# Phase one of a time-mixing and mixture-of-experts kernel: another order within a block, and two small operations on other engines

## Chip, cores and metric

One core of a Trainium2 chip. The metric is the device time of one execution in microseconds, the median of several; a single execution recorded by the profiler gives the rows below.

## What is computed

A layer with two halves on 4 sequences of 1024 tokens and 256 channels, all in float32. The first half is linear attention with decay (16 heads of 16 channels, blocks of 64 in the reference), the second a mixture of 8 experts, two for each token, with a capacity.

```python
x = x + attention(layernorm(x))
x = x + experts(layernorm(x))
# attention: each token is mixed with the one before (four mixtures), then
r, k, v = xr @ Wr.T, xk @ Wk.T, xv @ Wv.T;  g = gelu(xg @ Wg.T)
y = (r @ k * Wmat) @ v + (r @ state) * wb;  state = ws * state + (k * wk) @ v
out = (norm_per_head(y) * ln_w + ln_b) * g @ Wo.T
# experts: softmax over 8, the best two, a slot by running count per sequence,
# tokens over the capacity (320) dropped; silu(h @ w1) * (h @ w3) @ w2, weighted
```

## The kernel before

Phase one (up to about 356 us) does the attention half, the routing, and the first part of the first expert; phase two does the experts. Only phase one is touched. It takes 4096 tokens in 16 blocks of 256 (two halves of 128). A loop counter c runs over the blocks, and each engine has its own list of steps for one c, written out by hand, with semaphores between engines; an engine works its list strictly in order. Steps of different blocks stand in one list: while TensorE does the projections of block c + 1, it does the head products of c, the output projection of c - 1, the second transposes of c - 2 and the counts of c - 3. Below, a step's name with c in brackets says which block it serves.

For one block: statistics (VectorE, `stats1`), the norm's scale (GpSimd, `norm1`), normed x (ScalarE, `normed1`), transposes on TensorE (`turn1`, line 1187), their copy xT (ScalarE, `turned1`, 725). VectorE forms the difference to the token before and three mixtures (`shifted`, `mixing`, 888 and 897), GpSimd the fourth (`mixed_g`, 541 and 543). TensorE projects r and k (`project_r`, `project_k`), g (`project_g`; all line 1150) and v (`project_v`, 1172). ScalarE copies r twice from its accumulator pA: the whole (`receptance`, 644) and in two copies masked by the parity of the head (649), k (`key`, 657), v (`value`, 695). GpSimd multiplies the copy of r by its decay (`decayed_r`, 532), VectorE the turned k (`decayed_k`, 907).

Then come the products of the heads, with parts of TensorE's array. `scores` (1215) are 32-row by 128 products, `mask_scores` (VectorE, 917) multiplies each of four groups of heads by its decay mask, `within` (1254) multiplies a group with v in 128-row by 32-column products, `outer` (1206) has the same shape, and `across` (1245) multiplies the state by the decayed r in 32 by 32 products. All other TensorE work is full width, 128 by 128. VectorE keeps the state (`state_a`, 924 and 928; `state_b`, 940).

After that: group norm (`square_y`, `group_sums` 1269, `group_var`, `group_rstd`, `spread` 1279, `normed_y` 956), gate (`scaled` 744, `gated` 574), output projection (`project_o`, 1290), residual (963), second norm, transposes (`turn2`, 1299), `logits` (1307), `logit_exp`, the best two (`best_two`, 986 to 997), `tally`, `count` on TensorE (1316 and 1317), `slots` (1013 to 1026, with the cast of slot numbers), and `scatter` on GpSimd (559 and 564): four indirect DMAs that write 256 rows to their slots.

Every fourth block ends a sequence; then `slots` has three small operations more (1017 to 1021). At the start, `decay_tables` (ScalarE) and `bonus` (VectorE, 865, in two parts around the first `decayed_k`) make the tables. The SP queue loads x, clears the slots (16 writes of 662 KB, once GpSimd has made the empty rows), writes each block's result (458), and issues the first three expert weights behind the outputs of blocks 2, 3 and 8 (453; 896 KB each). ScalarE and GpSimd split these into a high and a low part, one quarter a block (`weight_high` 718, `weight_low` 549). The last blocks share the lists with the first expert's early tiles (`early_...`).

Of the kernel before, what the change touches and what calls it, by code (L numbers as in the profile page):

```python
# [23 lines left out]
ALU = mybir.AluOpType  # L24
# [3 lines left out]
P = 128  # L28
# [3 lines left out]
N = C // H  # L32
# [228 lines left out]
def phase_a(nc, sb, ps, ctx, sem, ident, x, maa, decay_row, decay_ch, u_row, weights, lnw, lnb, gateT, disp, out,  # L261
# [79 lines left out]
    top = sb("top", [P, TPS, 8])  # L341
# [38 lines left out]
    kt_done, kdec_ready, kv_done, state_ready = sem("kt_done"), sem("kdec_ready"), sem("kv_done"), sem("state_ready")  # L380
    att_done = sem("att_done")
# [8 lines left out]
    count_done, slot_ready, sent = sem("count_done"), sem("slot_ready"), [sem(f"sent{k}") for k in range(2)]  # L390
# [35 lines left out]
    def on_sync(sp):  # L426
# [29 lines left out]
        for b in range(STEPS):  # L456
# [4 lines left out]
            if b in (2, 3, 8):  # L461
                first_weights((2, 3, 8).index(b))
# [8 lines left out]
    def on_gpsimd(pool):  # L471
# [108 lines left out]
        for c in range(-2, TAIL):  # L580
            if c == -1:
                tables()
            decayed_r(c)
            mixed_g(c)
            if c == 0:
                empty_rows()
            weight_low(c - PIECE0 - 1)
            scatter(c - 4)
            norm1(c + 2)
            norm2(c - 2)  # L590
            gated(c - 1)
            chain.reset()

        mixed_g(15)
        decayed_r(15)
        scatter(11)
        chain.reset()
        weight_low(10)
        norm2(13)
        gated(14)  # L600
        weight_low(11)
# [7 lines left out]
        early_index()  # L609
        scatter(14)  # L610
# [4 lines left out]
    def on_scalar(act):  # L615
# [24 lines left out]
        def receptance(b):  # L640
            if 0 <= b < STEPS:
                act.wait_ge(proj_done[0], b + 1)
                wait(act, rdec_ready, b)
                nc.scalar.copy(rT[:], pA[:]).then_inc(rT_ready, 1)
# [41 lines left out]

        def value(b):
# [32 lines left out]
        def turned1(b):  # L720
            if 0 <= b < STEPS:
# [3 lines left out]
                nc.scalar.copy(xT[b % 2][:, :, 1:], pX[:]).then_inc(xT_ready, 1)  # L725
                act.wait_ge(xT_ready, b + 1)
# [1220 lines left out]
```

## Time and profile before

| | |
|---|---|
| median of 3 executions | 900.86 us (900.44 to 902.57) |
| profiled execution | 901.32 us |
| its span, first to last instruction | 899.4 us |
| TensorE busy | 846.6 us, 94% |
| VectorE, ScalarE, GpSimd busy | 486.9, 460.6, 458.8 us |

PE is TensorE's matrix multiplication, PEld its weight load, DVE VectorE, ACT ScalarE, POOL GpSimd, SPq the queue of SyncE. The span holds everything between the first and the last instruction; the profiled execution's time has some 2 us around it. Matmuls overlap, so a group's time is read from its start to the start of the next one.

### The profile page before, as it was taken

How to read it: one execution, taken by the hardware profiler on the slowest of the kernel's cores; microseconds unless marked ns; L12 is line 12 of the kernel's file. 1: busy time of each engine (PE TensorE's matmuls, PEld its weight loads, DVE VectorE, ACT ScalarE, POOL GpSimd, SP SyncE). 2: the span in 40 equal slices, each digit the busy share in tenths (PEclk: the TensorE clock that was granted, in tenths of full speed). 3: DMA queues.
4: the chain of work that ended last, by engine and by line, in shares of the span. 5: the costliest groups of instructions: out<-in, count | busy, mean ns of one | idle time of the engine just before them, and what ended most of it. 6: DMA issues, size and time to landing. Idle time of an engine off the chain costs nothing. (4 is left out here: it accounts for less than half of the span.)

```text
span 899.4 us, 19129 instructions
## 1 busy us (share of the span) xinstructions
PE 846.6 (94%) x6919; PEld 721.9 (80%) x6920; DVE 486.9 (54%) x1207; ACT 460.6 (51%) x844; POOL 458.8 (51%) x496
## 2 busy tenths in 40 slices
PE   3999899999999998989999999997999999999995
PEld 2778687887788876878889898787889879889885
DVE  6887799899989876133442433441351443342430
ACT  3557676776777775353443543442452444353331
POOL 5445577677677665372355362336246136437124
PEclk9999999999999999989999999999999999999998
DMA  5850221212111122753126154116316125314013
GB/s 153 316 195 25 90 90 50 84 63 79 38 38 49 56 73 79 204 141 79 42 88 115 42 112 91 42 45 99 87 57 117 45 60 100 85 42 54 7 18 42
DMA packets 50470, 74.01 MB, mean 82 GB/s; under 512 B 5056, under 2 KB 42176, under 8 KB 50368
## 3 DMA queue, kind: packets, MB, share of 16 engines
q1 hardware_dynamic: 35488, 53.46, 18.4%
q0 software_dynamic: 14592, 19.18, 12.8%
q8 instruction: 64, 1.05, 0.5%
q14 instruction: 38, 0.31, 0.1%
q10 hardware_dynamic: 288, 0.01, 0.0%
HBM read 38.41 MB, written 34.22 MB: 81 GB/s over the span
## 5 line engine op out<-in xcount | busy, mean ns | idle before, releaser
L1557 POOL TENSOR_TENSOR wlo<-wraw,whi 128x448 fp32r<-128x448 f32 x84 | 102.7, 1225 | 211.4 <-ACT whi L1614 211.3
L1834 PE MATMUL p<-xh,whi 128*128 128x512 f32 (+1 forms) x504 | 191.2, 379 | 13.7 <-PEq L1467 5.7
L1751 DVE TENSOR_TENSOR hid<-gated,p 128x512 f32<-128x512 f32 (+1 forms) x126 | 81.1, 643 | 212.6 <-ACT gated L1628 212.6
L1836 PE MATMUL p<-xh,wlo 128*128 128x512 f32 (+1 forms) x504 | 190.5, 378 | 0.0
L1835 PE MATMUL p<-xl,whi 128*128 128x512 f32 (+1 forms) x504 | 189.6, 376 | 0.0
L1565 POOL DMA_INDIRECT out<-ysb,index x80 | 125.7, 1571 | 92.7 <-ACT ysb L1650 59.2
L1628 ACT ACTIVATE gated<-p 128x512 f32<-128x512 f32 (+1 forms) x126 | 71.0, 563 | 187.1 <-PE p L1836 187.1
L1854 PE MATMUL py<-whi,hh 128*128 128x256 f32 x469 | 136.3, 291 | 6.1 <-DVE hl L1759 3.3
L1856 PE MATMUL py<-whi,hl 128*128 128x256 f32 x469 | 133.5, 285 | 0.0
L1855 PE MATMUL py<-wlo,hh 128*128 128x256 f32 x469 | 133.2, 284 | 0.0
L1834 PEld LDWEIGHTS p<-xh,whi 128*128 128x128 f32 x504 | 95.1, 189 | 33.9 <-issue 12.2
L1835 PEld LDWEIGHTS p<-xl,whi 128*128 128x128 f32 x504 | 95.4, 189 | 18.9
L1836 PEld LDWEIGHTS p<-xh,wlo 128*128 128x128 f32 x504 | 95.1, 189 | 18.9
L1854 PEld LDWEIGHTS py<-whi,hh 128*128 128x128 f32 x469 | 90.0, 192 | 7.2 <-DVE hl L1759 3.5
L1650 ACT ACTIVATE ysb<-py,weight 128x256 f32<-128x256 f32 x67 | 31.8, 475 | 123.0 <-PE py L1856 107.3
L1759 DVE TENSOR_TENSOR hl<-hid,hh 128x512 fp32r<-128x512 f32 (+1 forms) x126 | 89.2, 708 | 3.5 <-ACT hh L1637 2.9
L1855 PEld LDWEIGHTS py<-wlo,hh 128*128 128x128 f32 x469 | 90.2, 192 | 0.4
L1856 PEld LDWEIGHTS py<-whi,hl 128*128 128x128 f32 x469 | 90.0, 192 | 0.0
L1733 DVE TENSOR_TENSOR xl<-pt,xh 128x512 fp32r<-128x512 f32 x33 | 22.7, 691 | 113.0 <-ACT xh L1620 113.0
L564 POOL DMA_INDIRECT disp<-row,slot_i x64 | 65.0, 1016 | 33.5 <-issue 14.2
L917 DVE TENSOR_TENSOR attm<-pS,dmask 128x512 f32<-128x512 f32 x128 | 79.4, 682 | 2.9 <-PE pS L1215 2.2
L1637 ACT CAST hh<-hid 128x512 fp32r<-128x512 f32 (+1 forms) x126 | 72.7, 577 | 1.1 <-DVE hid L1751 1.1
(197 smaller groups left out, 1427.3 us busy)
## 6 DMA issues: line engine op xcount, KB each, us to landing
wraw<-in_w SPq DMA_DIRECT2D x24, 896.0 KB, 4.9
disp<-wraw SPq DMA_DIRECT2D x16, 662.5 KB, 9.5
xtok<-disp SPq DMA_DIRECT2D x16, 530.0 KB, 5.2
x_ring<-in_x SPq DMA_DIRECT2D x16, 256.0 KB, 3.8
out<-x SPq DMA_DIRECT2D x16, 256.0 KB
xtok<-disp SPq DMA_DIRECT2D x8, 265.0 KB, 6.1
out<-ysb,index POOLq DMA_INDIRECT x80, 3.8
disp<-row,slot_i POOLq DMA_INDIRECT x64
```

The lines of the kernel that those rows point to most:

```text
L917: nc.vector.tensor_tensor(attm[g][:], pS[:, :, g // 2, g % 2, :], group_mask(g), ALU.mult).then_inc(attm_ready[g], 1)
L1557: nc.gpsimd.tensor_tensor(wlo[e.const % 2][m][:, cut], wraw[k][:, cut], whi[e.const % 2][m][:, cut].bitcast(F32), ALU.subtract).then_inc(w ...
L1565: nc.gpsimd.indirect_dma_start(out, bass.IndirectOffsetOnAxis(ap=index[e.const % 2][:, t:t + 1], axis=0), ysb[j % NY][:], None, compute_op ...
L1637: nc.scalar.copy(hh[(u * NCH + q) % 2][:, f, 0:w], hid[k][:, 0:w]).then_inc(hh_ready, 1)
L1751: nc.vector.tensor_tensor(hid[k][:, 0:w], gated[k][:, 0:w], p3[k][:, 0:w], ALU.mult).then_inc(hid_ready, 1)
L1759: nc.vector.tensor_tensor(hl[s][:, f, 0:w], hid[k][:, 0:w], hh[s][:, f, 0:w].bitcast(F32), ALU.subtract).then_inc(hl_ready, 1)
L1834: nc.tensor.matmul(dst[:, 0:w], hi[m][:, wcut], xh[xcut], start=(kt == 0), stop=False)
L1835: nc.tensor.matmul(dst[:, 0:w], hi[m][:, wcut], xl[xcut], start=False, stop=False)
L1836: ins = nc.tensor.matmul(dst[:, 0:w], lo[m][:, wcut], xh[xcut], start=False, stop=(kt == KT - 1))
L1854: nc.tensor.matmul(py[j % 2][:, 0:C], a, hi[:, cut], start=(f == 0), stop=False)
L1855: nc.tensor.matmul(py[j % 2][:, 0:C], a, lo[:, cut], start=False, stop=False)
L1856: ins = nc.tensor.matmul(py[j % 2][:, 0:C], b, hi[:, cut], start=False, stop=(f == FT - 1))
```

## The change

- VectorE forms the decayed r straight from the accumulator pA (`decayed_r`), at the head of its block; the copy of r on ScalarE and the product on GpSimd are gone.
- ScalarE casts the slot numbers (`slot_number`), after VectorE has found them; the copy of the two best on VectorE gives way to a memset of the other six places.
- The step lists of TensorE, VectorE, ScalarE and GpSimd are in another order, among them: `across` of the first half behind `spread`, that of the second between `project_r` and `project_k`; the last group of `within` behind `project_o` of the next turn; `turn_k` ahead of `project_v`; `scores` of the first half behind `project_v`. `masked_kv` is a step of its own with a semaphore of its own.
- The first expert weight is issued behind the output of block 1 instead of 2, its first split stands one turn earlier at the end of ScalarE's list.
- Some waits that others imply are left out; `turn2` and `count` have a wait more each, for masks.

The lists behind the loops (blocks 14 and 15 and the early tiles) are reordered in the same manner and left out here.

```diff
-            if b in (2, 3, 8):
-                first_weights((2, 3, 8).index(b))
+            if b in (1, 3, 8):
+                first_weights((1, 3, 8).index(b))
...
-        def decayed_r(b):
-            if 0 <= b < STEPS:
-                pool.wait_ge(rT_ready, b + 1)
-                wait(pool, across_done, TPS * b)
-                if b == 0:
-                    pool.wait_ge(set_act, 2)
-                nc.gpsimd.tensor_tensor(
-                    r_dec[:].rearrange("p k (t i) -> p k t i", i=Q), rT[:].rearrange("p k (t i) -> p k t i", i=Q),
-                    rdecay[:].unsqueeze(2).to_broadcast([P, KT, TPS, Q]), ALU.mult).then_inc(rdec_ready, 1)
-
...
         for c in range(-2, TAIL):
-            if c == -1:
-                tables()
-            decayed_r(c)
+            weight_low(c - 4)
             mixed_g(c)
             if c == 0:
                 empty_rows()
-            weight_low(c - PIECE0 - 1)
             scatter(c - 4)
+            norm2(c - 2)
             norm1(c + 2)
-            norm2(c - 2)
+            if c == -2:
+                tables()
             gated(c - 1)
             chain.reset()
 
...
         for c in range(-1, TAIL):
-            normed2(c - 3)
-            if c == 0:
-                decay_tables()
-            receptance(c)
-            key(c)
+            slot_number(c - 4)
             turned2(c - 3)
-            keep_y(c - 1)
             square_y(c - 1)
+            normed1(c + 1)
             logit_exp(c - 3)
             value(c)
-            normed1(c + 1)
             group_rstd(c - 1)
-            weight_high(c - PIECE0)
             turned1(c + 1)
+            keep_y(c - 1)
             gate(c)
             scaled(c - 1)
+            column(c + 1)
+            if c == -1:
+                decay_tables()
+            pairs(c + 1)
+            normed2(c - 2)
+            weight_high(c - 3)
+            key(c + 1)
...
                                         ALU.mult).then_inc(kdec_ready, 1)
 
-        def mask_scores(b, t):
+        def decayed_r(b):
+            if 0 <= b < STEPS:
+                dve.wait_ge(pair_ready, b + 1)
+                wait(dve, across_done, TPS * b)
+                if b == 0:
+                    dve.wait_ge(set_act, 2)
+                nc.vector.tensor_tensor(
+                    r_dec[:].rearrange("p k (t i) -> p k t i", i=Q), pA[:].rearrange("p k (t i) -> p k t i", i=Q),
+                    rdecay[:].unsqueeze(2).to_broadcast([P, KT, TPS, Q]), ALU.mult).then_inc(rdec_ready, 1)
+
+        def mask(b, t, g):
             if 0 <= b < STEPS:
                 dve.wait_ge(att_done, TPS * b + t + 1)
-                for g in range(HGS):
-                    wait(dve, intra_done[g], TPS * b + t)
-                    nc.vector.tensor_tensor(attm[g][:], pS[:, :, g // 2, g % 2, :], group_mask(g), ALU.mult).then_inc(attm_ready[g], 1)
-
-        def state_a(b):
+                wait(dve, intra_done[g], TPS * b + t)
+                nc.vector.tensor_tensor(attm[g][:], pS[:, :, g // 2, g % 2, :], group_mask(g), ALU.mult).then_inc(attm_ready[g], 1)
+
+        def masked_kv(b):
             if 0 <= b < STEPS:
                 dve.wait_ge(kv_done, b + 1)
                 wait(dve, state_ready, TPS * b)
+                nc.vector.tensor_tensor(
+                    kvm[:].rearrange("p t c (a n) -> p (t c) a n", a=2), p_kv.rearrange("p t c (a n) -> p (t c) a n", a=2),
+                    parity[:].unsqueeze(1).unsqueeze(3).to_broadcast([P, TPS * KT, 2, N]), ALU.mult).then_inc(kvm_ready, 1)
+
+        def state_a(b):
+            if 0 <= b < STEPS:
+                dve.wait_ge(kvm_ready, b + 1)
+                wait(dve, state_ready, TPS * b)
                 wait(dve, across_done, TPS * b)
-                chain.link(nc.vector.tensor_tensor(
-                    kvm[:].rearrange("p t c (a n) -> p (t c) a n", a=2), p_kv.rearrange("p t c (a n) -> p (t c) a n", a=2),
-                    parity[:].unsqueeze(1).unsqueeze(3).to_broadcast([P, TPS * KT, 2, N]), ALU.mult))
                 for k in range(KT):
                     ins = nc.vector.scalar_tensor_tensor(state[1][:, k, :], state[0][:, k, :], sdecay[:, k:k + 1], kvm[:, 0, k, :],
                                                          ALU.mult, ALU.add)
...
                 chain.link(nc.vector.reciprocal(lrec[:], lsum[:]))
                 chain.link(nc.vector.tensor_tensor(prob, lexp[:], lrec[:].unsqueeze(2).to_broadcast([P, TPS, E]), ALU.mult))
                 for t in range(TPS):
-                    chain.add(nc.vector.max(top[:, t, :], prob[:, t, :]))
+                    chain.add(nc.vector.max(two[:, t, :], prob[:, t, :]))
                 chain.sync()
-                chain.link(nc.vector.tensor_copy(two[:, :, 0:2], top[:, :, 0:2]))
+                chain.link(nc.vector.memset(two[:, :, 2:8], -2.0))
                 for t in range(TPS):
                     chain.add(nc.vector.match_replace(mark[:, t, :], two[:, t, :], prob[:, t, :], -1.0))
                 chain.sync()
...
                     chain.add(nc.vector.tensor_scalar(limit[:], base[:], float(CAP), None, ALU.add))
                     chain.add(nc.vector.tensor_scalar(before[1 - r][:, 0, :], base[:], 1.0 / P, None, ALU.mult))
                 chain.link(nc.vector.tensor_tensor(slotf[:], slotf[:], took[r][:], ALU.mult))
+                wait(dve, slot_ready, b)
                 for t in range(TPS):
                     chain.add(nc.vector.max(slot_top[:, t, :], slotf[:, t, :]))
                 chain.sync()
-                nc.vector.tensor_copy(slot_i[r][:], slot_top[:, :, 0:2]).then_inc(slot_ready, 1)
+                dve.sem_inc(slot_found, 1)
 
...
 
         for c in range(-2, TAIL):
-            mixing(c, 1)
-            normed_y(c - 2)
-            mask_scores(c - 1, 1)
-            tally(c - 4)
-            state_b(c - 1)
-            slots(c - 4)
-            mixing(c, 2)
+            decayed_r(c)
+            residual(c - 2)
             stats1(c + 2)
-            residual(c - 2)
             logit_max(c - 3)
...
             stats2(c - 2)
             if c == 0:
...
                 slot_tables()
             group_var(c - 1)
             best_two(c - 3)
-            mask_scores(c, 0)
-            state_a(c)
+            tally(c - 3)
+            mask(c, 0, 0)
+            mask(c, 0, 1)
+            mask(c, 0, 2)
+            mask(c, 0, 3)
+            masked_kv(c)
             if c == -1:
                 decay_logs()
                 center_v()
                 head_parity()
             shifted(c + 1)
             mixing(c + 1, 0)
+            state_a(c)
+            normed_y(c - 1)
+            mixing(c + 1, 1)
+            mask(c, 1, 0)
+            mask(c, 1, 1)
+            mask(c, 1, 2)
+            mask(c, 1, 3)
+            state_b(c)
+            mixing(c + 1, 2)
+            slots(c - 3)
             chain.reset()
...
         def project_r(b):
             if 0 <= b < STEPS:
-                wait(pe, state_ready, TPS * b - 1)
+                pe.wait_ge(mixed_ready[0], b + 1)
+                wait(pe, kvm_ready, b)
                 project(b, 0, pA)
 
         def project_k(b):
             if 0 <= b < STEPS:
+                pe.wait_ge(mixed_ready[1], b + 1)
                 wait(pe, gT_ready, b)
                 project(b, 1, pB)
 
         def project_v(b):
             if 0 <= b < STEPS:
                 pe.wait_ge(mixed_ready[2], b + 1)
+                pe.wait_ge(pair_ready, b + 1)
+                pe.wait_ge(rdec_ready, b + 1)
                 if b == 0:
                     pe.wait_ge(set_dve, 2)
-                pe.wait_ge(pair_ready, b + 1)
                 for t in range(TPS):
                     for c in range(KT):
                         ins = nc.tensor.matmul(pA_tok[:, t, :], mixed[2][:, c, t * Q:(t + 1) * Q], WV[:, c, :],
...
 
         def project_g(b):
             if 0 <= b < STEPS:
-                pe.wait_ge(kT_ready, b + 1)
+                pe.wait_ge(mixed_ready[3], b + 1)
                 project(b, 3, pB)
 
         def turn1(b):
...
         def scores_a(b):
             if 0 <= b < STEPS:
-                pe.wait_ge(kT_ready, b + 1)
-                pe.wait_ge(pair_ready, b + 1)
+                wait(pe, lexp_ready, b - 2)
+                wait(pe, slot_found, b - 3)
                 pe.wait_ge(kdec_ready, b + 1)
-                wait(pe, attm_ready[HGS - 1], TPS * b)
-                wait(pe, x2T_ready, b - 2)
-                wait(pe, lexp_ready, b - 2)
-                wait(pe, slot_ready, b - 3)
                 scores(b, 0)
 
         def scores_b(b):
...
             if 0 <= b < STEPS:
                 pe.wait_ge(xn2_ready, b + 1)
+                pe.wait_ge(attm_ready[HGS - 1], min(TPS * b + 6, TPS * STEPS))
                 for t in range(TPS):
...
                 r = b % 2
                 n = TPS + (b % SPB == SPB - 1)
                 pe.wait_ge(took_ready, b + 1)
+                pe.wait_ge(attm_ready[HGS - 1], min(TPS * b + 8, TPS * STEPS))
                 nc.tensor.matmul(pS[:, 1, 0, 0, 0:n * E], ones[:], before[r][:, 0:n, :].rearrange("p t e -> p (t e)"), start=True, stop=False)
...
 
         for c in range(-1, TAIL):
+            turn2(c - 3)
+            project_o(c - 2)
+            within(c - 1, 1, 3)
+            turn_k(c)
+            logits(c - 3)
             group_sums(c - 1)
-            across(c, 0)
+            project_v(c)
             scores_a(c)
+            turn1(c + 1)
             outer(c)
-            turn1(c + 1)
             project_g(c)
             spread(c - 1)
+            across(c, 0)
             within(c, 0, 0)
             scores_b(c)
             within(c, 0, 1)
             within(c, 0, 2)
-            across(c, 1)
             within(c, 0, 3)
             project_r(c + 1)
+            across(c, 1)
+            within(c, 1, 0)
             project_k(c + 1)
-            for g in range(HGS):
-                within(c, 1, g)
+            within(c, 1, 1)
+            within(c, 1, 2)
             count(c - 3)
-            turn2(c - 2)
-            project_o(c - 1)
-            logits(c - 2)
-            project_v(c + 1)
-            turn_k(c + 1)
...
```

## Rows read from the trace of the kernel before

**Rows 1.** VectorE timeline, one decayed-keys row a block: start us, us, what.

```profile
94.49 0.69 DVE L907 TENSOR_TENSOR k_dec<-pS,kdecay 128x512 f32<-128x512 f32 x1
...
118.76 0.69 DVE L907 TENSOR_TENSOR k_dec<-pS,kdecay 128x512 f32<-128x512 f32 x1
...
137.78 0.69 DVE L907 TENSOR_TENSOR k_dec<-pS,kdecay 128x512 f32<-128x512 f32 x1
...
215.17 0.69 DVE L907 TENSOR_TENSOR k_dec<-pS,kdecay 128x512 f32<-128x512 f32 x1
...
235.42 0.69 DVE L907 TENSOR_TENSOR k_dec<-pS,kdecay 128x512 f32<-128x512 f32 x1
...
311.53 0.69 DVE L907 TENSOR_TENSOR k_dec<-pS,kdecay 128x512 f32<-128x512 f32 x1 [0.40 <-PE pS L1195]
```

**Rows 2.** Stretches: length, PE, PEld, DVE, ACT, POOL busy (x), granted clock, DMA, GB/s.

```profile
102.50:106.00 3.50, 3.47 (x48) 2.09 (x52) 3.46 (x8) 2.49 (x4) 0.00 (x0) 0.74 0.00 0
...
200.00:216.00 16.00, 16.00 (x172) 13.11 (x174) 15.23 (x41) 10.98 (x21) 11.82 (x17) 1.00 0.11 32
```

**Rows 3.** TensorE timeline of one normal block: start us, us, line, output and inputs.

```profile
199.37 1.89 PE L1150 MATMUL pB<-mixed,w_in_sb 128*128 128x256 f32 x8
201.10 0.60 PE L1279 MATMUL pX<-ident,grstd 128*128 128x128 f32 x4
...
203.06 0.65 PE L1254 MATMUL pY<-attm,v_pad 128*32 128x128 f32 x16
203.63 0.64 PE L1245 MATMUL pY<-r_dec,state 32*32 32x128 f32 x16
204.20 0.43 PE L1254 MATMUL pY<-attm,v_pad 128*32 128x128 f32 x8
204.56 1.99 PE L1150 MATMUL pA<-mixed,w_in_sb 128*128 128x256 f32 x8
206.39 1.89 PE L1150 MATMUL pB<-mixed,w_in_sb 128*128 128x256 f32 x8
208.21 1.08 PE L1254 MATMUL pY<-attm,v_pad 128*32 128x128 f32 x32
209.22 0.39 PE L1316 MATMUL pS<-before,ones 128*128 128x16 f32 x2
```

**Rows 4.** TensorE timeline, two waits: idle before and its releaser in brackets.

```profile
102.53 0.63 PE L1279 MATMUL pX<-ident,grstd 128*128 128x128 f32 x4 [2.94 <-ACT xT L725]
...
232.95 1.35 PE L1172 MATMUL pA<-w_in_sb,mixed 128*128 128x256 f32 x5 [1.09 <-DVE mixed L897]
```

**Rows 5.** ScalarE timeline at the start and at the first weight piece.

```profile
19.61 1.27 ACT L649 ACTIVATE r_pair<-pA,parity 128x512 f32<-128x512 f32 x2
...
101.33 0.56 ACT L718 CAST whi<-wraw 128x448 fp32r<-128x448 f32 x1 [3.77 <-DMA wraw<-in_w]
```

**Rows 6.** SP queue: output of block 1, issue of the first expert weight.

```profile
73.02 0.37 SPq L458 DMA_DIRECT2D out<-x  x1
...
94.44 0.50 SPq L453 DMA_DIRECT2D wraw<-in_w  x1
```

**Rows 7.** VectorE timeline at the start, and a mixture in a long block.

```profile
16.84 0.75 DVE L874 BATCH_NORM_STATS2 st<-x_ring 128x6 f32<-128x256 f32 x2
17.62 0.25 DVE L877 BATCH_NORM_AGGREGATE mv<-st 128x2 f32<-128x6 f32 x2
17.79 2.16 DVE L865 SCALAR_TENSOR_TENSOR dmask<-ident,u_sb,dmask 128x128 f32<-128x128 f32 x8
23.52 0.69 DVE L907 TENSOR_TENSOR k_dec<-pS,kdecay 128x512 f32<-128x512 f32 x1 [3.58 <-issue]
...
230.29 2.61 DVE L897 SCALAR_TENSOR_TENSOR mixed<-diff,maa_sb,xT 128x256 f32<-128x256 f32 x2
```

**Rows 8.** Groups up to 330 us: busy us, mean ns, idle before.

```profile
L532 POOL TENSOR_TENSOR r_dec<-rT,rdecay 128x512 f32<-128x512 f32 x16 | 20.8, 1300 | 17.7 <-ACT rT L644 17.6
...
L644 ACT COPY rT<-pA 128x512 f32<-128x512 f32 x16 | 9.1, 569 | 11.9 <-PE pA L1150 11.9
...
L1026 DVE CAST slot_i<-slot_top 128x4 int32<-128x4 f32 x13 | 2.8, 218 | 0.4
```

More of the change, by code:

```diff
@@ L389, in phase_a @@
     logit_done, lmax_ready, lexp_ready, took_ready = sem("logit_done"), sem("lmax_ready"), sem("lexp_ready"), sem("took_ready")
-    count_done, slot_ready, sent = sem("count_done"), sem("slot_ready"), [sem(f"sent{k}") for k in range(2)]
+    count_done, slot_found, slot_ready, sent = sem("count_done"), sem("slot_found"), sem("slot_ready"), [sem(f"sent{k}") for k in range(2)]
     dve_chain, pool_chain = sem("dve_chain"), sem("pool_chain")
@@ L638, in normed2, with pairs @@
                 ins.then_inc(xn2_ready, 1)
-        def receptance(b):
+        def pairs(b):
             if 0 <= b < STEPS:
                 act.wait_ge(proj_done[0], b + 1)
-                wait(act, rdec_ready, b)
-                nc.scalar.copy(rT[:], pA[:]).then_inc(rT_ready, 1)
                 if b == 0:
@@ L685, in logit_exp, with slot_number @@
                 ins.then_inc(lexp_ready, 1)
+        def slot_number(b):
+            if 0 <= b < STEPS:
+                act.wait_ge(slot_found, b + 1)
+                wait(act, sent[b % 2], SENT * (b // 2))
+                nc.scalar.copy(slot_i[b % 2][:], slot_top[:, :, 0:2]).then_inc(slot_ready, 1)
         def value(b):
@@ L725, in turned1, with column @@
                 nc.scalar.copy(xT[b % 2][:, :, 1:], pX[:]).then_inc(xT_ready, 1)
+        def column(b):
+            if 0 <= b < STEPS:
                 act.wait_ge(xT_ready, b + 1)
@@ L789, in on_scalar @@
         normed2(13)
+        gate(15)
         scaled(14)
-        gate(15)
-        square_y(15)
         early_hi(0)
+        slot_number(12)
         early_hi(1)
         turned2(13)
+        square_y(15)
         keep_y(15)
@@ L798, in on_scalar @@
         group_rstd(15)
+        early_gate(0)
+        scaled(15)
         normed2(14)
-        scaled(15)
-        early_gate(0)
+        slot_number(13)
+        early_hidden_hi(0)
         turned2(14)
@@ L828, in on_vector @@
         chain.add(nc.vector.memset(state[0][:], 0.0))
-        chain.add(nc.vector.memset(two[:], -2.0))
         chain.reset()
@@ L1074, in on_vector @@
             mixing(c + 1, 0)
-            chain.reset()
-        normed_y(13)
-        mixing(15, 1)
-        mask_scores(14, 1)
-        tally(11)
-        state_b(14)
-        mixing(15, 2)
-        slots(11)
-        chain.reset()
+            state_a(c)
[8 more added lines that the diff above has]
+            slots(c - 3)
+            chain.reset()
+        decayed_r(15)
+        residual(13)
         logit_max(12)
-        residual(13)
         stats2(13)
         decayed_k(15)
+        group_var(14)
         best_two(12)
-        group_var(14)
-        mask_scores(15, 0)
         tally(12)
+        mask(15, 0, 0)
+        mask(15, 0, 1)
+        mask(15, 0, 2)
+        masked_kv(15)
+        mask(15, 0, 3)
         normed_y(14)
         state_a(15)
-        mask_scores(15, 1)
+        mask(15, 1, 0)
+        mask(15, 1, 1)
+        mask(15, 1, 2)
+        mask(15, 1, 3)
         slots(12)
@@ L1237, in across @@
                 wait(pe, state_ready, TPS * b + t)
-                pe.wait_ge(rdec_ready, b + 1)
                 if t == 0:
-                    wait(pe, ysq_ready, b)
                     wait(pe, y_ready, b)
```

58 lines of the change are left out of this document (30 added, 28 removed).

## Prediction

> **What bounds the kernel now.** The change touches the first 360 us alone: sixteen blocks of 256 tokens, and the hand-over to the experts. I began with the distance between blocks, read at one VectorE operation that runs once in each, the decayed keys. Eight of the ten blocks from 118.76 to 311.53 take some 19.02 us, as 118.76 to 137.78; two take 20.25, as 215.17 to 235.42; the block from 94.49 takes 24.27 [rows 1]. The check: 8 x 19.02 + 2 x 20.25 = 192.7, and 311.53 - 118.76 = 192.8. So there are three things to look at: the normal block, the two long ones, and the very long one.
>
> In a normal block TensorE is busy for 16.00 of 16.00 us, VectorE for 15.23 [rows 2]. A busy TensorE can hide waits, so I took the order of its groups in one block and read from start to start [rows 3]. Groups follow one another with no idle mark; what is left between them is a price that comes with the shape. The same projection of eight records takes 1.73 us when full-width work stands on both sides (199.37 to 201.10), 1.83 when it comes after the 32-column products of the heads (204.56 to 206.39), and 1.82 when such products follow (206.39 to 208.21). The heads' products take 0.36 us for one group of heads (204.20), 0.57 for two (203.06) and 1.01 for four (208.21): 0.22 for a group and 0.14 for each visit. So **the normal block is bound by TensorE**, and a change of tile shape costs it about 0.10 on entering a full-width group, 0.09 on leaving one, and 0.14 for a visit to the narrow ones. That two groups follow each other with waits between (206.39) costs nothing.
>
> The very long block is another matter: TensorE sat idle for 2.94 us until ScalarE had copied xT, at 102.53 [rows 4], and ScalarE had stood for 3.77 us in front of the first piece of the expert weights, for a DMA [rows 5]. That load had been issued at 94.44, behind the output of block 2 [rows 6]. Behind the idle time the granted clock was 0.74 from 102.5 to 106 [rows 2]: a stretch partly at 1.2 instead of 2.4 GHz. Together 24.27 - 19.02 = 5.25 us. The long blocks are those in which the slot counts of a whole sequence are closed: TensorE waits 1.09 us for VectorE's third mixture [rows 4].
>
> **The change part by part.**
>
> *Order on TensorE.* All matmuls stay; their neighbours change. Against before, four full-width groups now end in front of narrow ones (values, output projection, receptance, first turn): 4 x 0.09 = 0.36. The group sums no longer do: -0.09. Three full-width groups come behind narrow ones and did not (keys, gate, turned keys): 3 x 0.10 = 0.30. The heads are visited five times instead of four: 0.14. Sum **+0.71 us a block**; 12 changes of shape become 16. All of it lies on the path, since TensorE has no idle time in the block. From block 0 to block 15 that is 15 x 0.71 = +10.7 us. Pairs of shapes that the trace lacks (full-width to 32-row scores, scores to first turn) are taken at these values. Bounds: four more changes at 0.09 and nothing more, 0.36 a block (5.4 us); four at the dearest, a visit and a full-width entry, 0.24 each, 0.96 a block (14.4 us). A gain is excluded as long as no change of shape goes away. I take 0.71, as it is put together from the very groups that move.
>
> The rows show that the price stands at a change of shape, and not at a wait. The Trainium skill, page TensorEngine Tiling (Array Packing), section Key Properties, says that a change of tiling mode, not of the tile alone, drains TensorE; that speaks against this order. By the drain alone, priced at the 0.09 of leaving, the sum would be 899.3 us; the trace agrees with a drain, and has the price of entering beside it.
>
> *First weights.* Their load goes from behind block 2's output to behind block 1's on SP. Block 1's output left at 73.02 [rows 6]; the load then stands behind one load of x, as before, and waits for the empty rows, which are written earlier, since GpSimd no longer has the decayed receptance in front of them. Its first reader on ScalarE moves the other way in the block, from the middle of the fourth to the end of the third, still most of a block behind (some 16 us, an estimate from the order of the list). It took 6.9 us before (94.44 to 101.33, [rows 5, 6]). So the wait goes, and with it the slow clock: -5.3 us. Late next there is nothing until the third weight, whose load and pieces keep their distance.
>
> *VectorE.* It takes in the decayed receptance, one operation from the accumulator of the same shape as the decayed keys, 0.69 us [rows 1], and gives up the cast of slot numbers, 0.22 [rows 8]; the copy of the two best becomes a memset. Its work in a normal block was 15.23 / 16 x 19.02 = 18.1 us [rows 2], so it becomes about 18.6. With TensorE at 19.0 + 0.7 = 19.7 some 1.1 us of room are left, where there were 0.9. The closing of a sequence, which cost 1.23 us in two blocks, now stands at the end of the block, and behind it VectorE has to wait for the output projection in any case before the residual. I take both as covered: 2 x 1.23 = -2.5 us. Bounds: 0 to -2.5.
>
> The new wait on VectorE is the receptance: it stands at the head of the block, and residual, both statistics, decayed keys and masks queue behind it. In a normal block the pair copies are made in the block before, and the accumulator is ready. At the start it is not: the pair copies end at 20.88, or 20.3 without the 0.57 us copy of r ahead of them [rows 5, 8]. The first half of the bonus, 2.16 us, ran at 17.79 behind the statistics of x (16.84 to 17.79) and in front of a wait of 3.58 us [rows 7]; now both run behind the receptance. 20.4 + 0.7 + 1.0 + 2.2 gives 24.3 for the first decayed keys instead of 23.52: **+0.8**. Bounds: 0, if a later wait takes it up, and 2.2, the whole bonus.
>
> *ScalarE and GpSimd* lose 0.57 us (the copy of r) and 1.30 us (the product) a block [rows 8]; ScalarE gets the cast of slot numbers. They are busy for 10.98 and 11.82 of 16 us [rows 2], so neither is on the path. The scatter now waits for VectorE, then ScalarE; behind it on GpSimd stand the second norm and the gate product, which are due only at the block's end. Taken as zero; if that cover is gone, a wait of the cast's size, 0.2 us a block, 3 us in all.
>
> **The sum**, against the profiled execution's 901.3 us: + 10.7 - 5.3 - 2.5 + 0.8 = +3.7, 905.0 (its span of 899.4 us grows by as much; the 1.9 us around it stay). The profiled execution was 0.46 above the median of the runs shown, so I forecast **904.6 us** on the median's scale. The hand-over to the experts is reordered too, with the same work and about as many changes of shape; taken as zero.
>
> **The rivals.**
>
> *Half the price.* Only the drain counts in the new places, 0.36 a block: 904.6 - 5.3 = 899.3. For it: entry prices depend on what ran before, and I have them from other pairs. Against: the 1.83 of [rows 3].
>
> *No price, a faster kernel.* The spacing at the changes is another thing, such as waits checked in order, of which the new order has fewer. Then the block stays at 19.0 and only the gains are left: 904.6 - 10.7 = 893.9. Against: waits between groups of one shape cost nothing.
>
> *VectorE becomes the bound; slower still.* The masks of the first half end just before the second scores need them. If operations held up by GpSimd bring VectorE's block above 19.7, the second scores wait. In the long block two mixing operations took 2.61 us [rows 7], beside GpSimd's work. The point is 1.1 us more work than I count. Half a microsecond beyond it, 15 times, is +7.5: 912.1. Against: the GpSimd product is gone, and its long operations now fall on waits.
>
> *The load is no earlier in effect.* Should the first weights again come late, 5.3 come back: 909.9. Against: 16 us for a transfer of 6.9.
>
> **How the numbers follow.** The forecast has a chance of 0.38, half price 0.28, no price 0.20, VectorE 0.09, the late load 0.05. The range from 896 to 910.5 holds the forecast, half price, the late load and the near part of no price; outside lie most of no price and of VectorE, about 0.2. A measurement here can tell about 0.3%, 2.7 us, from no change. Slower by more than that: most of the forecast (0.34), VectorE and the late load, **0.48**. Within: half price and the lower edge of the forecast, **0.30**. Faster: no price and a little of half price, **0.22**. Since both signs hold much, the forecast's own range is 902.5 to 907.
>
> **What would show it.** In the changed profile a normal block should take 19.6 to 19.9 us with TensorE busy throughout; the keys' projection, now between visits to the heads, should take about 1.92 us from start to start. The blocks that close a sequence should be as long as the others. No TensorE wait for xT near 100 us, and a granted clock of 1.00 there. The first decayed keys should start near 24.3 us. The forecast is wrong if blocks take 19.0 (no price), if the second scores wait for masks (VectorE), or if the blocks before 95 us differ by more than a microsecond each.

## The result, and the profile after

The changed kernel takes 905.96 us (median of 14 runs, 903.49 to 907.84) against 900.77 us for the kernel before on the same chip (14 runs, 898.75 to 904.02): a ratio of 1.0052, interval 1.0038 to 1.0066. It is slower, as forecast, by 5.2 us where 3.7 were forecast. The profiled execution took 905.69 us, its span 904.0 us: 4.6 us more than the span of before.

The first view is again the distance between blocks, at the decayed keys (VectorE timeline of the kernel after: start us, us, what).

```profile
25.00 0.69 DVE L903 TENSOR_TENSOR k_dec<-pS,kdecay 128x512 f32<-128x512 f32 x1
...
98.20 0.66 DVE L903 TENSOR_TENSOR k_dec<-pS,kdecay 128x512 f32<-128x512 f32 x1
117.97 0.66 DVE L903 TENSOR_TENSOR k_dec<-pS,kdecay 128x512 f32<-128x512 f32 x1
...
216.83 0.66 DVE L903 TENSOR_TENSOR k_dec<-pS,kdecay 128x512 f32<-128x512 f32 x1
236.60 0.66 DVE L903 TENSOR_TENSOR k_dec<-pS,kdecay 128x512 f32<-128x512 f32 x1
...
315.69 0.66 DVE L903 TENSOR_TENSOR k_dec<-pS,kdecay 128x512 f32<-128x512 f32 x1
```

From 98.20 on all blocks take 19.77 us; the two that close a sequence, such as the one to 236.60, are no longer than the rest, and the very long one [rows 1] is gone (98.20 to 117.97). But every one of them is 0.75 us longer than a normal block of before.

The stretches of the kernel after that answer to [rows 2] (length, busy time of PE, PEld, DVE, ACT and POOL, granted clock, DMA share, GB/s):

```profile
102.50:106.00 3.50, 3.50 (x51) 2.58 (x49) 3.46 (x9) 2.76 (x4) 3.01 (x7) 1.00 0.14 46
200.00:216.00 16.00, 16.00 (x208) 12.17 (x206) 12.83 (x35) 10.63 (x20) 9.90 (x16) 1.00 0.07 24
```

The clock is 1.00 where it had been 0.74, and TensorE is as busy as before, 16.00 of 16, though a block now lasts longer for the same matmuls. VectorE is less busy, 12.83 instead of 15.23. TensorE's only waits, of all blocks, lie before 58 us and in the hand-over to the experts behind 320 us: none for xT near 100 us, none for a mask in between. So the longer block is TensorE's own. Where it goes stands in its timeline (the kernel after, part of one block; the number at the end counts records):

```profile
195.84 1.04 PE L1283 MATMUL pX<-blockdiag,ysq 128*128 128x8 f32 x8
196.74 1.97 PE L1193 MATMUL pA<-w_in_sb,mixed 128*128 128x256 f32 x8
198.64 1.15 PE L1235 MATMUL pS<-r_pair,kT 32*128 32x256 f32 x16
...
205.84 1.99 PE L1168 MATMUL pA<-mixed,w_in_sb 128*128 128x256 f32 x8
207.77 0.64 PE L1259 MATMUL pY<-r_dec,state 32*32 32x128 f32 x16
208.34 0.43 PE L1268 MATMUL pY<-attm,v_pad 128*32 128x128 f32 x8
208.69 2.00 PE L1168 MATMUL pB<-mixed,w_in_sb 128*128 128x256 f32 x8
210.62 0.64 PE L1268 MATMUL pY<-attm,v_pad 128*32 128x128 f32 x16
211.19 0.40 PE L1332 MATMUL pS<-before,ones 128*128 128x16 f32 x2
...
213.95 0.43 PE L1268 MATMUL pY<-attm,v_pad 128*32 128x128 f32 x8
214.31 0.66 PE L1216 MATMUL pS<-ident,kT 128*128 128x128 f32 x4
214.80 0.96 PE L1322 MATMUL pS<-gate_sb,x2T 128*128 128x8 f32 x8
```

The keys' projection stands alone between visits to the heads: 208.69 to 210.62, 1.93 us from start to start, and the receptance 205.84 to 207.77, 1.93. In [rows 3] the two ran one behind the other for 1.83 and 1.82. The values take 1.90 (196.74 to 198.64). The four groups of heads of the second half, one visit of 1.01 before, are now three: 0.35 (208.34), 0.57 (210.62) and 0.36 (213.95). No row here has an idle mark. The group sums take 0.90 (195.84 to 196.74) with a full-width group behind them; before, with a narrow one behind them, they took 0.88 (195.96 to 196.84).

The first weights: SP issues them at 77.31, and ScalarE reaches their first piece at 91.39 with no wait, where it had stood for 3.77 us [rows 5, 6]. SP's queue in the kernel after:

```profile
77.31 0.50 SPq L453 DMA_DIRECT2D wraw<-in_w  x1
```

ScalarE's timeline in the kernel after:

```profile
91.39 0.56 ACT L709 CAST whi<-wraw 128x448 fp32r<-128x448 f32 x1
```

And the start, on VectorE (in brackets the idle time in front and what ended it). The statistics that wait for the second load of x, in the kernel before:

```profile
8.47 0.75 DVE L874 BATCH_NORM_STATS2 st<-x_ring 128x6 f32<-128x256 f32 x2 [3.23 <-DMA x_ring<-in_x]
```

In the kernel after:

```profile
9.22 0.75 DVE L870 BATCH_NORM_STATS2 st<-x_ring 128x6 f32<-128x256 f32 x2 [4.00 <-DMA x_ring<-in_x]
...
21.26 0.69 DVE L914 TENSOR_TENSOR r_dec<-pA,rdecay 128x512 f32<-128x512 f32 x1 [2.29 <-ACT r_pair L634]
21.87 0.74 DVE L870 BATCH_NORM_STATS2 st<-x_ring 128x6 f32<-128x256 f32 x2
...
22.81 2.15 DVE L861 SCALAR_TENSOR_TENSOR dmask<-ident,u_sb,dmask 128x128 f32<-128x128 f32 x8
```

The decayed receptance waits for the pair copies, and statistics, bonus and decayed keys (25.00) queue behind it, as the prediction said. The first decayed keys start 1.48 later (25.00 against 23.52, [rows 7]).

To put the span's 4.6 us together, a step is needed that has the same work behind it in both orders. The decayed keys are none: the new order turns the keys ahead of the values' projection, so in block 15 that projection now falls behind the last decayed keys. The scores of the second half are such a step. Their rows in blocks 0 and 15, and the first down product of the experts, on TensorE in the kernel before:

```profile
29.46 1.15 PE L1215 MATMUL pS<-r_pair,kT 32*128 32x256 f32 x16 [0.90 <-DVE attm L917]
...
316.97 1.15 PE L1215 MATMUL pS<-r_pair,kT 32*128 32x256 f32 x16
...
359.00 0.39 PE L1854 MATMUL py<-whi,hh 128*128 128x256 f32 x1 [2.78 <-DVE hl L1044]
```

And in the kernel after:

```profile
30.91 1.15 PE L1235 MATMUL pS<-r_pair,kT 32*128 32x256 f32 x16 [0.20 <-DVE attm L922]
...
322.02 1.15 PE L1235 MATMUL pS<-r_pair,kT 32*128 32x256 f32 x16
...
364.02 0.39 PE L1878 MATMUL py<-whi,hh 128*128 128x256 f32 x1 [2.78 <-DVE hl L1055]
```

The start is +1.45; the fifteen blocks take 291.11 instead of 287.51, +3.60 (15 times 0.75, less 5.25 and 2.46, would be 3.54); the hand-over takes 42.00 instead of 42.03; the experts' part behind it is 0.43 shorter, well within its scatter (538.1 to 541.4 us in the eleven profiles of this document, none of which touches that part).

### The profile page after: what moved, and what is told of

Its sections match the earlier page's. It is cut to its first block and busy times, and to the rows that moved or that the text cites. A ratio compares the mean times of both kernels' runs of the same rounds, so it can differ in the third digit from the quotient of the medians.

```text
span 904.0 us, 19201 instructions
## 1 busy us (share of the span) xinstructions
PE 855.4 (95%) x6919; PEld 714.7 (79%) x6920; DVE 467.6 (52%) x1206; ACT 455.8 (50%) x844; POOL 437.1 (48%) x480
```

## The experiments

The theory was the prediction's: each change of tile shape on TensorE has a price, and this order has 16 in a block where there were 12. Rivals: VectorE's added work, or waits, make the block longer; the price hangs on which steps are neighbours and not on the shapes. In what follows a block's length is the distance of decayed keys, and each run is compared with the kernel before on its chip, which took 900.6 to 901.8 us.

**The load by itself.** The kernel before, with only

```diff
-            if b in (2, 3, 8):
-                first_weights((2, 3, 8).index(b))
+            if b in (1, 3, 8):
+                first_weights((1, 3, 8).index(b))
```

> The kernel before, with one part of the change alone: the first expert weight is loaded behind the output of block 1 instead of 2. If the late load made the 24.27 us block, that block falls to about 19.0 us, TensorE waits nowhere near 100 us, the granted clock there is 1.00, all other blocks stay (19.02, and 20.25 where a sequence closes), and the time is 900.8 - 5.3 = 895.5 us. If something else made that block long (the rival: the copy of xT is late for another reason), it stays at 24.3 and the time at 900.8.

896.52 us (895.38 to 898.58), ratio 0.9949, interval 0.9935 to 0.9963. VectorE's decayed keys in this run:

```profile
95.04 0.69 DVE L907 TENSOR_TENSOR k_dec<-pS,kdecay 128x512 f32<-128x512 f32 x1
114.11 0.69 DVE L907 TENSOR_TENSOR k_dec<-pS,kdecay 128x512 f32<-128x512 f32 x1
133.12 0.69 DVE L907 TENSOR_TENSOR k_dec<-pS,kdecay 128x512 f32<-128x512 f32 x1
153.38 0.69 DVE L907 TENSOR_TENSOR k_dec<-pS,kdecay 128x512 f32<-128x512 f32 x1
```

The very long block has become 19.07 (95.04), 5.2 less; the closing block stays at 20.26 (133.12). The term of the load was right, and it needs nothing else of the change.

**The engines by themselves.** The kernel before, with the decayed receptance on VectorE from the accumulator, the slots' cast on ScalarE and the memset; TensorE's order and the late load stay.

```diff
             slots(c - 4)
+            if c != 0:
+                decayed_r(c)
             mixing(c, 2)
...
                 bonus(0)
+                decayed_r(0)
             decayed_k(c)
```

> The kernel before with the other half of the change alone: VectorE forms the decayed receptance from the accumulator (ahead of the third mixture; in block 0 behind the first half of the bonus), the copy of r and GpSimd's product are gone, ScalarE casts the slot numbers, the two best are not copied; all orders stay, the first weight comes as late as before. TensorE sets the block (the forecast): normal blocks stay at 19.02 us, the long block at 24.3, and the time is within 0.3% of 900.8; the blocks that close a sequence may give back up to 2 x 1.2 us, 898.4 at best. Rival, VectorE sets the block already and takes 0.69 us more: normal blocks 19.4 to 19.7, the time 906 to 911, the loss of the whole change without any new order on TensorE.

898.83 us (897.1 to 901.73), ratio 0.9973, interval 0.9959 to 0.9988. Normal blocks take 18.99, the closing ones still 20.17 and 20.10, the very long one 25.23. So VectorE's added work does not show in a block, and the closing blocks were not cured by the new engines. What the 2.4 us less of the median are, the profiled execution does not tell: at 901.46 us it is one of the slowest of the twelve, and near 100 us TensorE waits 3.67 us in it instead of 2.94, with a mean granted clock of 0.51 from 102.8 to 109.8 behind the wait.

**Fewer and more changes of shape.** Three versions of the changed kernel, differing from it on TensorE alone. The first puts the keys directly behind the receptance again (14 changes of shape in a block):

```diff
             project_r(c + 1)
+            project_k(c + 1)
             across(c, 1)
             within(c, 1, 0)
-            project_k(c + 1)
             within(c, 1, 1)
```

> The changed kernel with one step put back beside its like: the second half's product with the state goes behind the projection of the keys, so that receptance and keys stand together again and the heads are visited once less. Shapes (the forecast): 14 changes of shape instead of 16, less 0.09 + 0.10 + 0.14 = 0.33 us a block, the block 19.44 instead of 19.77, the time 906.0 - 15 x 0.33 = 901.0 us. Rival, the block is set by waits and their delays (the new semaphores, the longer way from keys to turned keys): the block stays at 19.77, the time at 906.

901.31 us (897.27 to 902.83), ratio 0.9987, interval 0.9974 to 1.0001; blocks of 19.44.

The second pulls the count into the heads' products (18 changes):

```diff
             within(c, 1, 1)
-            within(c, 1, 2)
             count(c - 3)
+            within(c, 1, 2)
```

> The changed kernel with the count of the slots put between the last two groups of heads instead of behind them: same work, 18 changes of shape. Shapes: one more visit to the heads (0.14) and one more full-width group left for them (0.09) and a little on entering, 0.25 us a block: 20.02 instead of 19.77, the time 906.0 + 15 x 0.25 = 909.8 us. Rival, waits: the count comes 0.2 us earlier and nobody waits for it, so the block stays at 19.77 or falls.

908.78 us (906.71 to 911.32), ratio 1.0089, interval 1.0072 to 1.0106; blocks of 20.01.

The third gathers the heads' work (11 changes):

```diff
             project_o(c - 2)
-            within(c - 1, 1, 3)
             turn_k(c)
...
             scores_a(c)
-            turn1(c + 1)
             outer(c)
+            turn1(c + 1)
...
             project_r(c + 1)
+            project_k(c + 1)
             across(c, 1)
             within(c, 1, 0)
-            project_k(c + 1)
             within(c, 1, 1)
             within(c, 1, 2)
+            within(c, 1, 3)
             count(c - 3)
```

> The changed kernel, all its parts kept, with TensorE's list alone regrouped: keys directly behind receptance, then the second half's product with the state and all four groups of its heads in one visit; outer products directly behind the scores. 11 changes of shape instead of 16 (12 in the kernel before). Shapes: 0.33 as above, 0.30 for the visit behind the output projection, 0.09 and a little for the outer products, 0.75 in all: the block 19.0 in every block, those that close a sequence too, the time 906.0 - 15 x 0.75 = 894.7 us. Rival, waits: the block stays near 19.8; rival, VectorE sets the block once TensorE is quick: it stays at 19.4 or more with VectorE without idle time.

893.92 us (892.59 to 895.66), ratio 0.9920, interval 0.9905 to 0.9935; blocks of 18.95, the closing ones too. TensorE's timeline in this run shows where a good part of the 0.82 us of a block went:

```profile
199.06 2.00 PE L1168 MATMUL pA<-mixed,w_in_sb 128*128 128x256 f32 x8
200.89 1.89 PE L1168 MATMUL pB<-mixed,w_in_sb 128*128 128x256 f32 x8
202.71 0.64 PE L1259 MATMUL pY<-r_dec,state 32*32 32x128 f32 x16
203.28 1.08 PE L1268 MATMUL pY<-attm,v_pad 128*32 128x128 f32 x32
204.29 0.40 PE L1332 MATMUL pS<-before,ones 128*128 128x16 f32 x2
```

Receptance and keys are back at 1.83 and 1.82, four groups of heads at 1.01. With 11, 12 (before), 14, 16 and 18 changes a block takes 18.95, 19.02, 19.44, 19.77 and 20.01: each step of the count lengthens it, by 0.07 to 0.21 a change. Apart from the kernel before, these are kernels with the same work on the same engines, and the order on TensorE alone decides. Not every change weighs the same. By the step lists, 6, 6, 10, 12 and 14 of the changes lie between full-width and narrow work, the others (5, 6, 4, 4 and 4) between two narrow shapes: one change of the second kind more goes with 0.07 (18.95 to 19.02, though there the engines differ too), one of the first kind with 0.12 to 0.17 (19.44 to 19.77 to 20.01). The same price shows at different steps: in the changed kernel the gate's projection takes 1.83 behind the outer products (200.69 to 202.52), the output projection 1.82 in front of a group of heads (212.13 to 213.95), and both take 1.73 among full-width work in the kernel before. So it goes with the shapes, and not with one pair of steps.

**The start.** The version with 11 changes, and in it `decayed_r(0)` behind the first half of the bonus:

```diff
-            decayed_r(c)
+            if c != 0:
+                decayed_r(c)
             residual(c - 2)
...
                 bonus(0)
+                decayed_r(0)
             decayed_k(c)
```

> The regrouped kernel (11 changes of shape) with the decayed receptance of block 0 put behind the first half of the bonus, as the statistics and the bonus then fill the wait for the pair copies again. If the new wait at the head of VectorE's list cost the 0.8 us that the forecast put down for the start, the first decayed keys come about 0.8 to 1.4 us earlier than 25.2, near 24.0, and the time falls from 893.9 to about 893. Rival, the late start is the late arrival of the second x load in that profile: the first decayed keys stay near 25 and the time at 893.9.

892.14 us (890.9 to 894.68), ratio 0.9906, interval 0.9888 to 0.9925. The first decayed keys start at 24.20 instead of 25.16, and some 0.6 us of it is left at the end (the last ones start at 303.58 instead of 304.19). The totals of the two versions overlap, so this gain is shown by the trace alone.

**The split in the old kernel.** The other way about: the kernel before with one piece of the new order, 13 changes of shape.

```diff
-            across(c, 1)
...
             project_r(c + 1)
+            across(c, 1)
+            within(c, 1, 0)
             project_k(c + 1)
-            for g in range(HGS):
+            for g in range(1, HGS):
                 within(c, 1, g)
```

> The kernel before with one step of the new order alone: the second half's product with the state and its first group of heads stand between the projections of receptance and keys. 13 changes of shape instead of 12, the visits to the heads stay four. Shapes: leaving receptance 0.09 and entering keys 0.10, 0.19 us a block: 19.21 instead of 19.02, the time 900.8 + 15 x 0.19 = 903.6 us. Rival, the price belongs to the changed kernel's waits and not to the shapes: 19.02 and 900.8.

910.49 us (907.24 to 913.49), ratio 1.0099, interval 1.0074 to 1.0123, and blocks of 20.0 us and more: a miss, by 7 us. The price of the shapes is there (keys 1.92 from start to start), but a wait has come that neither theory had. TensorE's timeline in one block of this run:

```profile
219.40 1.99 PE L1172 MATMUL pA<-w_in_sb,mixed 128*128 128x256 f32 x8 [0.66 <-DVE mixed L897]
```

VectorE's timeline ahead of it:

```profile
215.78 0.17 DVE L1013 TENSOR_TENSOR over<-pS,limit 128x16 f32<-128x16 f32 x1 [0.81 <-PE pS L1317]
...
216.77 2.58 DVE L897 SCALAR_TENSOR_TENSOR mixed<-diff,maa_sb,xT 128x256 f32<-128x256 f32 x2
```

GpSimd's timeline beside it:

```profile
216.69 1.10 POOL L543 TENSOR_TENSOR mixed<-mixed,xT 128x512 f32<-128x512 f32 x1
217.75 1.31 POOL L549 TENSOR_TENSOR wlo<-wraw,whi 128x448 fp32r<-128x448 f32 x1
```

VectorE waits for the count, which the split made later; the third mixture stands behind the slots in its list, begins 0.08 us after a GpSimd product, and takes 2.58 us; the values' projection waits for it. If that path is the cause, taking the slots out of it must cure it. So the same kernel with, on VectorE,

```diff
-            slots(c - 4)
             mixing(c, 2)
+            slots(c - 4)
```

> The kernel before with across(c,1) and within(c,1,0) between the receptance and the keys (one change of shape more, 13), as in the run old_split, and on VectorE the third mixture now stands ahead of the slots instead of behind them. If old_split's waits of 0.66 to 0.86 us for the third mixture came down the path count, slots, third mixture, they go, and what is left is the price of one more change of shape and visit: blocks of about 19.2 to 19.3 us, which is 0.8 less than in old_split, and about 904 us in all. The rival: the mixture is late for another reason (GpSimd's products beside it), whatever stands ahead of it; then the blocks stay at 20.0 us and the time near 910. A second rival: the slots, now later, hold up what stands behind them on VectorE, and the block takes 19.5 or more with TensorE waiting for something other than the mixture.

901.04 us (898.19 to 903.25), ratio 0.9993, interval 0.9974 to 1.0012. The waits for the third mixture are gone, so the path was their cause. The blocks were forecast too short all the same: most take 19.5 instead of 19.2 to 19.3, as TensorE now waits 0.26 us and more in front of the receptance for its mixture, which is the second rival in part; the two blocks without that wait take 19.2 and 19.3. And the time was forecast too long, since the closing blocks were not long any more (19.5) and the block from 96 us fell from 24.95 to 20.32, neither of which the forecast held.

**That line alone.** Hence the last run: the kernel before with the same move of one line on VectorE and nothing else.

> The kernel before, with one line moved: on VectorE the third mixture stands ahead of the slots instead of behind them. TensorE's order, the loads and the engines stay. If the closing blocks of the kernel before were long because their slots' work, which is longer there, stood ahead of the third mixture for which the values' projection waits, they fall from 20.25 to about 19.0 us and the normal blocks stay at 19.0, since nothing waits in them: two times 1.2 us less, some 899 us against 901.3. The rival: the closing costs its 1.2 us wherever it stands, as VectorE has too much to do in those blocks; then they stay at 20.2 us, with TensorE waiting for something else, and the time stays near 901.3. The very long block from 94 us stays in both, since the load of the first weights is not touched.

893.27 us (892.76 to 894.73), ratio 0.9915, interval 0.9896 to 0.9935: 7.35 us less, where 2.4 were expected. VectorE's decayed keys in this run:

```profile
95.32 0.69 DVE L907 TENSOR_TENSOR k_dec<-pS,kdecay 128x512 f32<-128x512 f32 x1 [1.15 <-PE pS L1195]
114.70 0.69 DVE L907 TENSOR_TENSOR k_dec<-pS,kdecay 128x512 f32<-128x512 f32 x1 [0.76 <-PE pS L1195]
...
209.64 0.69 DVE L907 TENSOR_TENSOR k_dec<-pS,kdecay 128x512 f32<-128x512 f32 x1 [1.15 <-PE pS L1195]
228.63 0.69 DVE L907 TENSOR_TENSOR k_dec<-pS,kdecay 128x512 f32<-128x512 f32 x1 [0.37 <-PE pS L1195]
```

ScalarE's first piece of the weights:

```profile
99.43 0.56 ACT L718 CAST whi<-wraw 128x448 fp32r<-128x448 f32 x1 [1.03 <-DMA wraw<-in_w]
```

TensorE's wait behind it:

```profile
100.62 0.63 PE L1279 MATMUL pX<-ident,grstd 128*128 128x128 f32 x4 [0.19 <-ACT xT L725]
```

The closing blocks are at 18.99 (209.64), as expected. The surprise is the very long block: 19.38 instead of 24.27, with the load still issued behind block 2's output. VectorE's timeline shows the link, here of the kernel before:

```profile
89.08 0.17 DVE L1013 TENSOR_TENSOR over<-pS,limit 128x16 f32<-128x16 f32 x1 [1.68 <-PE pS L1317]
...
90.25 1.72 DVE L897 SCALAR_TENSOR_TENSOR mixed<-diff,maa_sb,xT 128x256 f32<-128x256 f32 x2
```

The same stretch with the line moved:

```profile
88.29 2.02 DVE L897 SCALAR_TENSOR_TENSOR mixed<-diff,maa_sb,xT 128x256 f32<-128x256 f32 x2
90.24 0.16 DVE L1013 TENSOR_TENSOR over<-pS,limit 128x16 f32<-128x16 f32 x1
```

Before, VectorE stood for 1.68 us in front of the slots while the mixture, ready to run, stood behind them, and so did the residual, the output that waits for it and the load behind that output on SP. With the mixture first, the wait is filled. Measured from the decayed keys, the load is issued 1.38 us ahead (93.94) instead of 0.05 (94.44), and lands in 5.5 us instead of 6.9. ScalarE then waits 1.03 instead of 3.77, TensorE 0.19 instead of 2.94, and the granted clock stays at 1.00 behind it. So the earlier issue explains about half of what this block gained. Why the load itself is 1.4 us quicker was not settled: loads of this size land in 5.0 to 7.3 us in these profiles, and the scatters' queue moved 0.53 MB during the slower one and 0.31 MB during this one.

## Why the prediction came out as it did

**The price of the shapes** was the step that decided, and it held: blocks of 19.77 with TensorE busy throughout, within the 19.6 to 19.9 named, and the keys at 1.93 for 1.92. The measured price is 0.75 for 0.71. That it came so near is in part luck, as two entries of the sum were wrong and nearly cancel: the 0.09 credited to the group sums did not come (0.90 for 0.88), and the turned keys' 0.10 was 0.05 (0.49 from start to start, 0.44 behind full-width work). So not every group pays for the shape of its neighbours. The kernels with 11, 14, 16 and 18 changes rule out half price and no price. Neither of the two slower rivals came: the load had 14 us (77.31 to 91.39), and no scores waited for masks behind block 0. One sign of being wrong came by the letter: by the decayed keys the first two blocks differ by -1.94 and +2.79. This is the mark moving within the block; by the scores the first three differ by +0.59, +1.34 and +0.78.

Beside [rows 3] the prediction weighed the Trainium skill, page TensorEngine Tiling (Array Packing), section Key Properties, on changes of tiling mode draining TensorE. The trace agrees that changes of mode cost (1.93 for 1.73 between narrow products); the sum by the 0.09 of leaving alone, 899.3 us, did not come. What happens inside TensorE at a change, no run here shows.

**The load** was right in size: -5.3 predicted, -5.2 in the block when tried alone. **The long blocks** too (-2.46). Their cause the prediction did not name; the run with one line moved shows it: not VectorE's quantity of work, but the slots standing ahead of the third mixture. The new order happens to put them behind it.

**VectorE's room** was mis-sized on the safe side. Predicted were 18.6 us of work in a block; it is 12.83 of 16, some 15.9 of 19.77. The prediction added an operation and left the durations of the others as they were. Between 118 and 312 us a mixture took 640 ns on average before and 479 after, an operation of `state_b` (L940, now L950) 689 and 243, some 1.7 us a block together. With the engines alone they are already at 490 and 258, and VectorE at 13.93 of 16: so this came with the change of engines and not with the new order.

**The start** was +1.48 for +0.8, and the surplus is not the term that was forecast. 0.75 of it is the second load of x, which came at 9.22 instead of 8.47; in the eleven profiles it comes anywhere from 8.47 to 9.43, so this is one execution against another. From the load to the first decayed keys it is 15.78 instead of 15.05, +0.73, and the run that undoes the order of the queue gives back 0.96. Neither is exact: in the five kernels with the first half of the bonus ahead and the lists little changed (before, the load alone, the split with and without the line, the line alone) this distance is anywhere from 15.05 to 15.88.

**The hand-over** was taken as zero, and it is: 42.00 for 42.03.

Together: +0.7 on the blocks (+3.6 measured for +2.9), +0.6 at the start, nothing at the hand-over, -0.4 behind it; that is the 0.9 us by which the profiled span grew beyond the 3.7 of the sum.

## What to carry to other kernels

Where TensorE has no idle time, an order that cuts full-width work into pieces between narrow products is paid for at the changes of tile shape, so count the changes of both orders, those between full-width and narrow work above all, before counting what waits less. To say where a difference between two orders lies, measure from a step that has the same work behind it in both. An engine that waits at the head of its strictly ordered list holds back everything ready behind it, and the damage can show far away: here a transfer, another engine and the clock. What a large reordering gains may hang on one pair of steps; here a single line moved gave 7.35 us, with none of the new order's price.

## What the runs showed of the hardware

- A change of tile shape has no idle mark in TensorE's rows; it stands in the distance between starts alone (1.73 for the gate's projection among full-width work before, 1.93 for the keys' between narrow products after).
- In the split kernel two mixing operations took 2.58 us beside two GpSimd products of tensors in SBUF (216.69 and 217.75), where the same two take 1.01 in the kernel before with only the line moved (at 203.76), beside GpSimd's products with a scalar. The Trainium skill, page SBUF — State Buffer, section SBUF: two separate sides, says that a VectorE operation with two inputs in SBUF and a GpSimd operation reading SBUF hold a shared port by turns, each for a whole instruction. The 2.58 agrees. The 1.01 does not show a wait for a whole instruction: the two took 0.62 and 0.47, where one takes 0.48 with GpSimd at rest.
- Near 100 us the stretch at a lower clock came and went with the idle time ahead of it: 0.74 behind 2.94 us of TensorE's waiting [rows 2, 4], 1.00 behind 0.19 us in the kernel with the one line moved. In the hand-over it also comes behind little idle time: at 0.53 from 346.4 to 350.0 in the kernel before and from 350.6 to 354.2 in the kernel after, where TensorE had waited 0.68 us just ahead (344.67 and 349.29). There it differs from one execution to another: in the run with the fewest changes of shape a stretch of the hand-over stood at 0.72, and in its sister with the earlier start at 1.00, for 4.4 and 3.2 us of the same twelve matmuls. The window of the first of these runs (columns as above):

```profile
320.00:326.00 6.00, 6.00 (x25) 4.96 (x26) 3.78 (x22) 5.21 (x7) 3.30 (x6) 0.72 0.27 95
```

And of its sister:

```profile
319.40:325.40 6.00, 5.88 (x31) 4.68 (x32) 4.63 (x28) 5.93 (x9) 3.32 (x6) 1.00 0.26 95
```
